# A fused attention and feed-forward block: a new order of splits and sums, first sums moved to GpSimd, a new layout of the low-rank weights

## The edit

- Mixing of the tokens goes in the order 0, 4, 1, 5, ...; the token sums and the weight sums of heads 0 and 1 move from VectorE to GpSimd, and GpSimd's other sums stand one head earlier among its steps.
- In a head, VectorE's low split moves from before `c11` to behind `c12`, and the add of the squared Q from before `c21` to behind it. ScalarE's high split becomes one instruction, behind the square of K; the extraction of the scores moves one head later.
- Head 0 does `p7` before `p6`.
- The values' first split moves into the last head, the second into the middle of the first attention; one value group moves behind the norms' matmuls. A factor 0.5 in the norm becomes a factor 2 in `gqk`.
- GpSimd's tables wait for the first softmax, ScalarE's part of them moves to the third quad.
- `la_nat`, `a_sum` and `a_turn` get a layout with runs of 128 in place of 32: four loads for sixteen, sixteen stores for one.

```diff
             load_x(0)
-            load_x(1)
+            load_x(2)
...
-            load_x(2)
+            load_x(1)
             load_x(3)
...
-            sp.wait_ge(p4_mm, HEADS - 1)
+            sp.wait_ge(wlo_ok, HEADS - 1)
             load_v(0)
...
+            load_pair(3)
             sp.wait_ge(tab_ok, 1)
-            for q in range(4):
-                for c in range(KC):
-                    cols = slice(P * c + 32 * q, P * c + 32 * q + 32)
-                    sp.dma_start(la_nat[quadrant(q), c], lora_a[:, :, cols].rearrange("n r f -> r n f")).then_inc(la_in, 16)
-            load_pair(3)
+            for c in range(KC):
+                sp.dma_start(la_nat[quadrant(c)], lora_a[:, :, P * c:P * c + P].rearrange("n r f -> r n f")).then_inc(la_in, 16)
...
-            sp.dma_start(a_scr[:, :, :, RANK:].rearrange("p c g r -> p (c g) r"),
-                         a_turn[:].rearrange("p c g r -> p (c g) r")).then_inc(lora_out, 16)
+            for c in range(KC):
+                for q in range(4):
+                    sp.dma_start(a_scr[quadrant(q), c, :, RANK:], a_turn[quadrant(c), :, q, :]).then_inc(lora_out, 16)
...
+            def token_sums(n):
...
+                pool.wait_ge(mixf_ok, n + 1)
+                pool.wait_ge(mixhi_ok, 2 * n + 2)
+                gp.tensor_tensor(b11, b12, b11, ALU.subtract).then_inc(t_ok, 1)
...
+            combine(0, 0, 32, early=True)
...
+            combine(1, 1, 32, early=True)
+            for n in range(3):
+                token_sums(n)
...
+            token_sums(3)
...
-            combine(2, 0, 64)
             exp_in_place(sm("dt"), sm("t0"), sm("t1"))
+            combine(3, 1, 64)
...
             gp.memset(p_blocks[:], 0.0).then_inc(blocks_zero, 1)
+            pool.wait_ge(p_ok, 1)
...
             head_scores(HEADS - 1, 1)
-            value_group(0, 1, free=False)
...
             last.then_inc(vq_mm, 1)
+            value_group(0, 1, free=False)
...
             def head(h, slot, last_head=False):
                 first = isinstance(h, int) and h == 0
                 if not first:
                     post("c21", h - 1, 1 - slot)
-                    if not last_head:
-                        dve.wait_ge(p4_mm, h)
-                if not last_head:
-                    split_lo(h + 1, 1 - slot)
+                    if not (isinstance(h, int) and h == 1):
+                        add_squares(0, h - 1, q_sq, q_sum)
                 post("c11", h, slot)
...
                 post("c12", h, slot)
+                if last_head:
+                    split_v(0)
+                else:
+                    if not first:
+                        dve.wait_ge(p4_mm, h)
+                    split_lo(h + 1, 1 - slot)
                 post("c22", h, slot)
                 post("u3", h, slot)
-                if not first:
-                    add_squares(0, h, q_sq, q_sum)
...
-            v.tensor_scalar(tmp, tmp, 0.5, None, ALU.mult).then_inc(norm, 1)
```

More of the change, by code:

```diff
@@ L36 @@
 G = TOK // P
+MIX_ORDER = (0, 4, 1, 5, 2, 6, 3, 7)
 BPG = P // SEQ
@@ L378, in _, with combine, part @@
                              pattern=[[-1, P]], channel_multiplier=1).then_inc(const_ok, 1)
+            def combine(h, slot, count, early=False):
+                def part(name):
+                    return w_raw[slot][:, W[name] + 1, :]
+                if early:
+                    done, base = ws_start, h * 4
+                else:
+                    done, base = ws_ok, h * 4 - 8
+                    pool.wait_ge(wlo_ok, h - 1)
+                pool.wait_ge(w_in[slot], count)
+                gp.tensor_tensor(part("s1"), part("k1"), part("k2"), ALU.add).then_inc(done, 1)
+                gp.tensor_tensor(part("s3"), part("q1"), part("k1"), ALU.subtract).then_inc(done, 1)
+                pool.wait_ge(done, base + 2)
+                gp.tensor_tensor(part("s2"), part("s1"), part("q1"), ALU.subtract).then_inc(done, 1)
+                pool.wait_ge(done, base + 3)
+                gp.tensor_tensor(part("s4"), part("q2"), part("s2"), ALU.subtract).then_inc(done, 1)
+            def token_sums(n):
+                b11, b12, b21, b22 = (mix_f[:, chunks, HALF * i + P * n:HALF * i + P * n + P]
+                                      for chunks in (slice(0, 2), slice(2, 4)) for i in range(2))
+                pool.wait_ge(mixf_ok, n + 1)
+                pool.wait_ge(mixhi_ok, 2 * n + 2)
+                gp.tensor_tensor(b11, b12, b11, ALU.subtract).then_inc(t_ok, 1)
+                pool.wait_ge(t_ok, 4 * n + 1)
+                gp.tensor_tensor(b12, b22, b12, ALU.subtract).then_inc(t_ok, 1)
+                pool.wait_ge(t_ok, 4 * n + 2)
+                gp.tensor_tensor(b22, b22, b11, ALU.subtract).then_inc(t_ok, 1)
+                pool.wait_ge(t_ok, 4 * n + 3)
+                gp.tensor_tensor(b21, b21, b22, ALU.subtract).then_inc(t_ok, 1)
+            combine(0, 0, 32, early=True)
             pool.wait_ge(c_in, 16)
@@ L419, in exp_in_place @@
                 step(gp.tensor_tensor(x, poly, k, ALU.mult))
[L422 to L435, removed]
+            combine(2, 0, 64)
             step(gp.tensor_copy(sm("dt"), sm("log_dt")))
-            combine(2, 0, 64)
             exp_in_place(sm("dt"), sm("t0"), sm("t1"))
+            combine(3, 1, 64)
             step(gp.tensor_copy(sm("ea"), param("log_a")))
-            combine(3, 1, 64)
             exp_in_place(sm("ea"), sm("t0"), sm("t1"))
+            combine(4, 0, 96)
             step(gp.tensor_tensor(sm("t0"), sm("ea"), sm("dt"), ALU.mult))
@@ L451, in _ @@
             step(gp.tensor_copy(sm("ex"), sm("xr")))
-            combine(4, 0, 96)
+            combine(5, 1, 96)
             exp_in_place(sm("ex"), sm("t0"), sm("t1"))
-            combine(5, 1, 96)
+            combine(6, 0, 128)
             pool.wait_ge(bo_in, 16)
@@ L459, in _ @@
                                  ALU.add).then_inc(acc_set, 1)
-                combine(6 + n, n, 128)
-            with pool.Fori(4, HEADS // 2) as i:
+                combine(7 + n, 1 - n, 128 + 32 * n)
+            combine(9, 1, 160)
+            with pool.Fori(5, HEADS // 2) as i:
                 for j in range(2):
@@ L542, in mix_lora @@
                     if which == 0:
-                        weights = repeat(la_nat[:, :, n:n + 1, :].rearrange("p c n f -> p c (n f)"), 2, G)
-                        gates = repeat(repeat(gates, 2, 32), 1, KC)
-                        total, dims = a_sum[:], dict(x=KC, y=G)
+                        weights = repeat(la_nat[:, n, :], 1, G)
+                        gates = repeat(gates, 2, P)
+                        total = a_sum[:]
                     else:
@@ L548, in mix_lora @@
                         gates = repeat(repeat(gates, 2, RANK), 2, KC)
-                        total, dims = b_sum[:], dict(x=G, y=KC)
-                    term = total if n == 0 else gated[:].rearrange("p (x y r) -> p x y r", **dims)
+                        total = b_sum[:]
+                    if n == 0:
+                        term = total
+                    elif which == 0:
+                        term = gated[:].rearrange("p (g f) -> p g f", g=G)
+                    else:
+                        term = gated[:].rearrange("p (g c r) -> p g c r", g=G, c=KC)
                     if n > 0 or which == 1:
@@ L559, in _ @@
             pool.wait_ge(soft, 6 * 2 + 1)
-            pool.wait_ge(la_in, 16 * 16)
+            pool.wait_ge(la_in, 16 * KC)
             mix_lora(0)
@@ L604, in _ @@
             pe.wait_ge(mixw_ok, 1)
-            for g in range(G):
+            for n, g in enumerate(MIX_ORDER):
                 pe.wait_ge(x_in[g // 2], 16)
-                if g >= 6:
-                    pe.wait_ge(mixlo_ok, g - 5)
-                    if g == 6:
+                if n >= 6:
+                    pe.wait_ge(mixlo_ok, n - 5)
+                    if n == 6:
                         pe.wait_ge(mixf_ok, 1)
                 for c in range(KC):
-                    last = mm(bank(2 + g % 6)[:, P * c:P * c + P], x_nat[:, g, P * c:P * c + P],
+                    last = mm(bank(2 + n % 6)[:, P * c:P * c + P], x_nat[:, g, P * c:P * c + P],
                               mix_w[:, g, :], start=True, stop=True)
@@ L692, in _ @@
             pe.wait_ge(wlo_ok, 1)
-            pe.wait_ge(mixlo_ok, 4)
+            pe.wait_ge(mixlo_ok, 7)
             p1(0)
@@ L699, in _ @@
             p5(0)
+            pe.wait_ge(tlo_ok, 2)
+            p7(0)
             pe.wait_ge(tlo_ok, 3)
             p6(0)
-            p7(0)
             pe.wait_ge(tlo_ok, 4)
@@ L918, in split_hi, with mix_out @@
                                      w_raw[slot][:, lo + 1:hi + 1, :].rearrange("p b n -> p (b n)"), ACT.Copy)
[L920 to L925, removed]
+            def mix_out(n):
+                tok = slice(P * MIX_ORDER[n], P * MIX_ORDER[n] + P)
+                act.wait_ge(mix_mm, n + 1)
+                src = bank(2 + n % 6).rearrange("p (c t) -> p c t", c=KC)
+                if n % 2 == 1:
```

(98 more changed lines are left out.)

29 lines of the change are left out of this document (12 added, 17 removed).

## What the kernel has to compute

```python
W = weights[condition]                               # one 32x32 mixing matrix per batch
h = jnp.einsum('bct,bcd->bdt', x, W)                 # mixes the tokens of a batch
q = rms_norm(h @ Wq + bq, gq)                        # 512 -> 4096, 32 heads of 128,
k = rms_norm(h @ Wk + bk, gk)                        # normalized over all 4096
v = h @ Wv + bv
attn = softmax(q @ k.T / sqrt(128))                  # per head, 32 x 32 within a batch
x = x + (attn @ v) @ Wo + bo
K = 2.0 * einsum('hn,hnl->hl', Ct, exp(dtA * arange(512))).real    # state-space kernel
y = (causal_conv(x, K) + x * D) * mask               # by FFT in the reference
A_eff = einsum('bn,nri->bri', gate, lora_A)          # 16 low-rank pairs, mixed by gate
B_eff = einsum('bn,nor->bor', gate, lora_B)
x = x + y @ kernel + bias + B_eff(A_eff(y)) + B_shared(A_shared(y))
```

## Where the time went without the edit

| | before |
|---|---|
| median of 3 runs | 950.04 us (949.18 to 950.06) |
| the profiled execution | 949.06 us, its span 947.3 us |
| mean granted TensorE clock | 0.978 |
| TensorE matmul busy | 877.5 us (93%) |
| VectorE busy | 600.8 us (63%) |
| GpSimd busy | 438.2 us (46%) |
| ScalarE busy | 384.4 us (41%) |
| chain that ended last | PE 49%, ACT 3%, DVE 2% |

### Its profile

One profiled execution on the slowest core, in us unless ns is written; L12 is line 12 of the kernel. 1 busy time (PEld: TensorE's weight loads), 2 busy tenths in 40 slices (PEclk: granted clock), 3 DMA queues, 4 the chain that ended last, 5 costly groups with the idle time before them and its releaser, 6 DMA issues.

```text
span 947.3 us, 12406 instructions
## 1 busy us (share of the span) xinstructions
PE 877.5 (93%) x4529; PEld 722.6 (76%) x4529; DVE 600.8 (63%) x650; ACT 384.4 (41%) x523; POOL 438.2 (46%) x401
## 2 busy tenths in 40 slices
PE   5698799999999999997889989999999999999998
PEld 4586588777777777776678868888888888888466
DVE  5974977777777777774775634677666765534431
ACT  3454455555555555554342342314142323222410
POOL 0888822223333333303999433699639990000500
PEclk9898999999999999998989989999999999999999
DMA  5142111111111111102001112411141111157402
GB/s 161 45 129 53 44 44 44 44 44 37 31 43 44 44 44 44 44 15 74 19 27 45 45 31 65 38 48 41 44 90 45 45 45 47 71 195 199 124 12 78
DMA packets 83570, 56.51 MB, mean 60 GB/s; under 512 B 33639, under 2 KB 66759, under 8 KB 83415
## 3 DMA queue, kind: packets, MB, share of 16 engines
q1 hardware_dynamic: 82576, 55.67, 20.3%
q10 hardware_dynamic: 966, 0.48, 0.2%
HBM read 52.32 MB, written 3.82 MB: 59 GB/s over the span
## 4 chain that ended last, share of the span: by engine, by line
PE 49%; ACT 3%; DVE 2%; issue 1%; DMA 1%; ACTq 0%; DVEq 0%
PE psum L590 13%; PE psum L591 13%; PE psum L592 13%; PE psum L729 5%; PE psum L833 1%; PE psum L862 1%; PE psum L884 1%; DMA wv_raw<-in_wv 1%; DVE wv_lo L1270 1%; PE psum L845 0%; PE psum L787 0%; ACT x2p L1098 0%; PE psum L805 0%; DVE wv_lo L1351 0%; ACT ang L1070 0%
## 5 line engine op out<-in xcount | busy, mean ns | idle before, releaser
L636 PE MATMUL psum<-t_hi,w_hi 128*128 128x512 f32 x256 | 107.6, 420 | 36.2 <-DVE qk_sb L1224 20.9
L1144 DVE TENSOR_TENSOR w_lo<-w_raw,w_hi 128x1792 fp32r<-128x1792 f32 x32 | 66.9, 2091 | 103.6 <-ACT w_hi L917 103.6
L430 POOL TENSOR_TENSOR w_raw<-w_raw 128x256 f32<-128x256 f32 x30 | 25.3, 842 | 199.5 <-DMA w_raw<-in_wk 199.3
L590 PE MATMUL psum<-wv_hi,mix_hi 128*128 128x512 f32 x256 | 102.6, 401 | 8.0 <-DVE wv_lo L1270 5.1
L637 PE MATMUL psum<-t_lo,w_hi 128*128 128x512 f32 x256 | 102.0, 398 | 0.0
L638 PE MATMUL psum<-t_hi,w_lo 128*128 128x512 f32 x256 | 101.6, 397 | 0.0
L591 PE MATMUL psum<-wv_lo,mix_hi 128*128 128x512 f32 x256 | 101.5, 397 | 0.0
L1360 DVE TENSOR_TENSOR acc<-psum,acc 128x512 f32<-128x512 f32 x64 | 44.2, 690 | 90.4 <-PE psum L592 90.2
L592 PE MATMUL psum<-wv_hi,mix_lo 128*128 128x512 f32 x256 | 101.4, 396 | 0.0
L1000 ACT ACTIVATE sq<-qk_sb 128x1024 f32<-128x1024 f32 x31 | 32.9, 1063 | 158.4 <-issue 154.3
L636 PEld LDWEIGHTS psum<-t_hi,w_hi 128*128 128x128 f32 x256 | 49.2, 192 | 56.1 <-DVE qk_sb L1224 31.0
(11 more groups left out here) (233 smaller groups left out, 1958.0 us busy)
## 6 DMA issues: line engine op xcount, KB each, us to landing
w_raw<-in_wq SPq DMA_DIRECT2D x32, 256.0 KB, 2.9
w_raw<-in_wk SPq DMA_DIRECT2D x32, 256.0 KB, 3.2
wv_raw<-in_wv SPq DMA_DIRECT2D x8, 1024.0 KB, 5.4
toep<-kpad_dram SPq DMA_DIRECT2D x2, 4096.0 KB, 15.3
wo_raw<-in_wo SPq DMA_DIRECT2D x7, 1024.0 KB, 5.3
x_nat<-in_x SPq DMA_DIRECT2D x4, 512.0 KB, 5.9
acc<-in_x SPq DMA_DIRECT2D x1, 2048.0 KB, 10.0
out_dram<-o_stage SPq DMA_DIRECT2D x8, 256.0 KB, 2.0
```

The lines of the kernel that those rows point to most:

```text
L590: mm(out, lh, rh, start=(n == 0), stop=False)
L636: mm(bank(n), wh, hi[:, c, tok], start=(i == 0), stop=False)
L1144: v.tensor_tensor(w_lo[slot][:].rearrange("p b n -> p (b n)"), w_raw[slot][:, 1:8, :].rearrange("p b n -> p (b n)"), w_hi[slot][:].rearran ...
```

## Forecast, written ahead of the run

TensorE, busy for 93% of the span, sets the time, so gains come only where it waits or runs at the lower clock. Terms -20, -6, -2, -13, +2, +6 sum to -33, about 917 us; predicted 916, range 905 to 929.

## On the chip

Run time went down by 3.4%.

The changed kernel takes 917.59 us (median of 4 runs, 914.92 to 920.69) against 949.63 us before in the same comparison (949.18 to 950.06): a ratio of 0.9664, 95% interval 0.9633 to 0.9695. The profile is of an execution with a span of 915.6 us, 31.7 us under the 947.3 us of before.

The account below looks back on a forecast made before the run.

Parts of the forecast that it names:

- the term between heads and attention: Between heads and attention: waits for wv_lo (5.1 us) and p_blocks (5.4 us) go, steadier work raises the clock; -13 us.
- The heads' term: Loop over heads: nearly all of TensorE's 20.9 us of waits for c21 go, as the add moves behind it; -20 us.
- The early heads' term: Early heads: L1205 waits shrink as GpSimd's weight sums come one head earlier, -6 us, and some -2 for the lower clock.
- The start's term: Start: token sums on slower GpSimd, t_lo wait about unchanged, head 1 delayed 2 to 3 us by its low split; +2 us.
- The last stage's term: End: fifteen more stores on SyncE's queue, roughly 0.4 us each, delay the Toeplitz load and the convolution; +6 us.
- The strongest slower way: Every head and fourth quad: GpSimd's sums and tables late, heads stall 2 us each, about 960 us; slower given 0.04.

Follow-up runs that it names:

- the version that also moves other work: Changed kernel with square root and first exponential earlier, Toeplitz load ahead of stores, GpSimd's weight sums and accumulator add spread, tables behind second value split: 898.58 us.

## Looking back

### Why the prediction came out right in total, and where its steps were not

The forecast was 916 us, and 917.59 us was measured. That it came so near is partly luck: the term between heads and attention was 9.1 us too hopeful and that of the early heads 1.0, and the others were too cautious by 3.6, 3.1, 1.3 and 0.9 us, 8.9 in all. The reason it gave for its largest term is not the cause.

**The main cause: a ring of ScalarE and VectorE in every head was opened.** From head 8 on a head took 12.37 us before and takes 11.32 us now, TensorE's own work; over 22 heads that is 23.1 of the 31.7 us of span. The low split of the next head stood ahead of c11 on VectorE and waited for ScalarE's high split, which stood behind square, scaling and extraction, which waited for c12. One turn of that ring took 12.37 us. With nothing but the low split moved behind c12, the kernel before fell from 949.5 to 924.01 us; with the low split put back, the changed kernel rose to 964.21 us, at 13.09 us a head.

**The heads' term (-20, measured -23.1): size near, cause wrong.** The forecast said that TensorE waited for c21 because the add of the squared Q stood ahead of it on VectorE; the move of the low split was a help beside it, into VectorE's slack. It is the other way round. With only the add moved, the wait for c21 in these heads fell from 16.2 to 4.2 us and the time stayed (ratio 0.9998, 0.9989 to 1.0008): TensorE waited for u2 in its place, 5.9 us. With only the low split moved, 25.5 us went. The size came near by two errors. Of the 20.9 us of waits that the forecast took, 4.7 us lie in earlier heads; and a wait costs more than its row shows, since 16.2 us of waits cost 23.1: behind one of 0.68 us the next matmul started 1.07 us after the one ahead of it, where 0.23 is usual, and the one behind that 0.34 us later.

**The early heads' term (-8, measured -7.0): size right, stall shortened and not ended.** The forecast had the three waits for u2 (7.9 us) go, as GpSimd's weight sums come one head earlier. They went, but the sums are still late, and TensorE waits for the low split instead, 2.1 and 4.8 us. Two heads take 15.35 and 17.99 us, where two took 19.13 and 20.49. With two of these sums placed earlier the kernel took 910.11 us.

**The start's term (+2, measured -1.6).** The forecast left the 7.3 us wait for t_lo, the low parts of the token sums, as it was, and added 2 to 3 us for the later low split of head 1. TensorE does wait 1.7 us for that split, but the wait for t_lo fell to 1.1 us. With the token sums back on VectorE it is 3.0 us; which of the other edits shortened it, no run shows. The price of GpSimd as the slower engine falls later: with the token sums back on VectorE the kernel took 913.51 us, head 0's scores 0.8 us later and head 8's 5.4 us earlier. The medians differ by 4.1 us, and the intervals just overlap.

**The term between heads and attention (-13, measured -3.9): mis-sized.** The step that failed was that TensorE's wait of 5.4 us for p_blocks, the softmax's result, would go, as a value group fills the softmax. The group was put where ScalarE copies it out ahead of the square root, so VectorE waited 4.5 us for the root and 3.4 us for the exponential, and TensorE's wait is 5.7 us. With both moved ahead of those copies VectorE waited 0.5 and 1.9 us, and the kernel took 912.06 us. The forecast also did not see that the second value split, now in the middle of the attention and beside GpSimd's tables, makes TensorE wait 3.2 us; without the tables beside it the split takes 2.50 us in place of 4.17, in the version that also moves other work. The first value split was judged rightly: its wait of 5.1 us went.

**The last stage's term (+6, measured +5.1): right, by the mechanism that was named.** The forecast had fifteen more stores, at 0.4 us each, delay the Toeplitz load behind them on SyncE's queue. Sixteen stores hold the queue for 8.04 us where one held it for 0.60, the four stores behind them take 3.0 us in place of 5.9, so the load goes out 4.5 us later. The convolution waits 4.6 us for it, where it waited 1.9 us for its other operand, x2p, and starts at a granted clock of 0.50 (846 to 852 us of the span). With the load ahead of the stores the clock there is 1.00, and with that or with the one store of the old layout the stage is 102.7 us in place of 108.2. By their times alone neither is clear of the changed kernel.

**The strongest slower way** was that GpSimd would be late in every head and in the fourth quad. It is late in two heads; from head 6 to head 30 every head takes 11.32 us, and the fourth quad takes 54.69 us as before.

### What to carry to other kernels

When a loop's period is longer than the busiest engine's own work, follow one turn of it through the engines by start times before moving the instruction that the wait names: if the turn closes on itself, only opening the ring or shortening one of its members changes the time, and a move outside it just gives the wait another name. When work is moved to fill a wait, look at every engine that handles its result; here the copy-out of the filler stood ahead of the instruction that the wait was for. On a queue that runs in order, the transfer with a deadline goes first.

### What the runs showed of the hardware

VectorE's subtraction of two tiles in SBUF took 2.02 us alone and 4.63 us beside a GpSimd add of 4.55 us that began 1.8 us ahead of it; the value split took 2.50 and 4.17 us. The Trainium skill, "SBUF — State Buffer", section "Who interferes with whom", says that a VectorE instruction with two SBUF inputs contends with a GpSimd instruction that reads SBUF. The trace agrees: GpSimd's add is done at 101.45 + 4.55 = 106.0 us, and the split ends 1.9 us later, near the 2.02 us that it takes alone.

Sixteen stores of scratch took 8.04 us to issue when they went first, and in the run with the 4 MB load ahead of them twice that:

```profile
823.96 0.37 SPq L342 DMA_DIRECT2D toep<-kpad_dram  x1
824.77 16.25 SPq L345 DMA_DIRECT2D a_scr_dram<-a_turn  x16
```

The stores had time there: TensorE waited for none of what came behind them.

ScalarE's table load ran ahead of the wait of its instruction: at 412.25 us with the root first, the root itself at 414.88 us after 1.35 us of waiting. So a function placed early pays for its table while it waits.
